# Two of three passes of the split fp32 products as bf16, read with a stride of two from the fp32 words

### What does this kernel compute?

```python
# _L0_cond_ref: att = softmax(MLP(cond)); agg_w = att-weighted sum of 8 kernels [64, 64] per batch
out = jnp.einsum('boi,bih->boh', agg_w, x) + agg_b[:, :, None]
# _L0_ffn_ref: top-16 of 64 experts, rank 16 each
scores = xf @ Wr.T                         # then top_k, softmax of the top, scattered into G
h = jnp.einsum('nd,krd->nkr', xf, A)
out = jnp.einsum('nkr,kdr->nd', h * G[:, :, None], B) * SCALING
# _L1_cond_ref: grouped convolution, 9 taps, 4 groups, 64 channels, plus context and bias
out = lax.conv_general_dilated(x, weight, ..., padding=[(4, 4)], feature_group_count=4)
# _L1_ffn_ref
y = jnp.einsum('bsk,nk->bsn', x, qw.astype(jnp.float32) * sw) + bias
# the whole
x = x + L0_ffn(L0_cond(x));  x = x + L1_ffn(L1_cond(x))
```

### What does the change do?

A helper `upper` views a float32r tile as bf16 and takes the second half-word of each word, which has the word's upper 16 bits (the machine is little-endian); its elements lie two apart. The second pass of the products with A, B and q reads both operands in this way, in place of float32r. The third pass reads the lead in this way, in place of a bf16 copy, and its rest operand as before. In the mixing and the convolution the two leading passes remain one float32r matmul, and only the bf16 matmul's moving operand is read with the stride. The bf16 copies, their semaphores and the waits on them are gone. The order of the second passes changes: in `rest_of` and `project` they stand with the third passes, and in `quantized` all eight `z_hi` matmuls of a half stand ahead of the eight `z_lo` ones. `project` and `quantized` now wait for the lead at their first passes, and for the rest later. A part of the products' low bits is left out, since the upper half is the word cut and not rounded.

```diff
+        def upper(plane):
+            return plane.bitcast(bf16).rearrange("p (n two) -> p n two", two=2)[:, :, 1]
...
-            def hg_round(t, half):
-                cs, ts = slice(half * KH, (half + 1) * KH), slice(t * P, (t + 1) * P)
-                pool.wait_ge(hg_hi_sb, 2 * t + half + 1)
-                pool.tensor_copy(hg_bf[:, cs, ts], hg_hi[:, cs, ts].bitcast(f32)).then_inc(hg_bf_sb, 1)
...
-                act.wait_ge(x_hi_sb, c + 1)
-                act.activation(x_bf[:, c, :], x_hi[:, c, :].bitcast(f32), ACT.Copy).then_inc(x_bf_sb, 1)
...
             def hidden_part(bank, c, t, part, first, final):
-                w, v = (x_hi, x_lo, x_bf)[part], a_lo_of(c) if part == 2 else a_hi[:, c, :]
-                return pe.matmul(ps[:, bank, :], w[:, c, t * P:(t + 1) * P], v,
+                w, v = (x_hi, x_lo, x_hi)[part], (a_hi[:, c, :], upper(a_hi[:, c, :]), a_lo_of(c))[part]
+                w = w[:, c, t * P:(t + 1) * P]
+                if part >= 1:
+                    w = upper(w)
+                return pe.matmul(ps[:, bank, :], w, v,
                                  start=(first and part == 0), stop=(final and part == 2))
...
@@ rest_of
-                    for part in range(2):
-                        hidden_part(P1[t], c, t, part, c == 0, False)
+                    hidden_part(P1[t], c, t, 0, c == 0, False)
                 for c in chunks:
+                    hidden_part(P1[t], c, t, 1, False, False)
                     last = hidden_part(P1[t], c, t, 2, False, c == LC - 1)
...
@@ mixed
-                    last = pe.matmul(ps[:, bank, at:at + P], p_lo[:, t, ks], agg_bf[:, t, :], start=False, stop=True)
+                    last = pe.matmul(ps[:, bank, at:at + P], p_lo[:, t, ks], upper(agg_hl[:, t, 0, :]), start=False, stop=True)
...
@@ project
                     pe.matmul(ps[:, X1[h], :], hg_hi[:, c, ts], b_hi[:, c, hs], start=(c == 0), stop=False)
-                    pe.matmul(ps[:, X1[h], :], hg_lo[:, c, ts], b_hi[:, c, hs], start=False, stop=False)
...
-                    return pe.matmul(ps[:, X1[h], :], hg_bf[:, c, ts], b_lo[:, c, hs], start=False, stop=(c == JC - 1))
+                    pe.matmul(ps[:, X1[h], :], upper(hg_lo[:, c, ts]), upper(b_hi[:, c, hs]), start=False, stop=False)
+                    return pe.matmul(ps[:, X1[h], :], upper(hg_hi[:, c, ts]), b_lo[:, c, hs], start=False, stop=(c == JC - 1))
...
@@ convolve
-                        pe.matmul(ps[:, Z[bt] + g // 2, at:at + P], runs_lo[:, bt * NG + g, s:s + M], taps_bf[:, s, g, :],
+                        pe.matmul(ps[:, Z[bt] + g // 2, at:at + P], runs_lo[:, bt * NG + g, s:s + M], upper(taps[:, s, g, 0, :]),
                                   start=False, stop=False)
...
@@ quantized
                     for c in range(LC):
                         if h == 0 and c % (LC // 2) == 0:
+                            pe.wait_ge(z_hi_sb, 2 * t + c // (LC // 2) + 1)
+                        pe.matmul(ps[:, Y[h], :], z_hi[t % 2][:, c, :], q_hi[:, c, hs], start=(c == 0), stop=False)
+                    for c in range(LC):
+                        if h == 0 and c % (LC // 2) == 0:
                             pe.wait_ge(z_lo_sb, 2 * t + c // (LC // 2) + 1)
-                        for part, w in enumerate((z_hi[t % 2], z_lo[t % 2])):
-                            last = pe.matmul(ps[:, Y[h], :], w[:, c, :], q_hi[:, c, hs],
-                                             start=(c == 0 and part == 0), stop=(c == LC - 1 and part == 1))
+                        last = pe.matmul(ps[:, Y[h], :], upper(z_lo[t % 2][:, c, :]), upper(q_hi[:, c, hs]),
+                                         start=False, stop=(c == LC - 1))
```

More of the change, by code:

```diff
@@ L85, in adaln_ffn_core @@
         xt_end = free[0]
-        hg_bf = sb("hg_bf", [P, JC, ROWS], bf16)
-        x_bf = hg_bf
         late_at = [free[0]]
@@ L93, in adaln_ffn_core @@
         agg_hl = sb("agg_hl", [P, T, 2, P], f32r)
-        agg_bf = sb("agg_bf", [P, T, P], bf16)
         late_end = free[0]
@@ L111, in adaln_ffn_core @@
         taps_end = free[0]
-        taps_bf = sb("taps_bf", [P, NQ, NG, P], bf16)
         runs_at = [free[0]]
@@ L218, in adaln_ffn_core @@
         soft, soft_exp, att_sb, att_own_sb = sem("soft"), sem("soft_exp"), sem("att_sb"), sem("att_own_sb")
-        x_hi_sb, x_lo_sb, x_bf_sb = sem("x_hi_sb"), sem("x_lo_sb"), sem("x_bf_sb")
+        x_hi_sb, x_lo_sb = sem("x_hi_sb"), sem("x_lo_sb")
         a0_hi_sb, a1_hi_sb, a0_lo_sb, a1_lo_sb = sem("a0_hi_sb"), sem("a1_hi_sb"), sem("a0_lo_sb"), sem("a1_lo_sb")
@@ L222, in adaln_ffn_core @@
         mix_step, agg_w_sb, agg_hi_sb, agg_lo_sb = sem("mix_step"), sem("agg_w_sb"), sem("agg_hi_sb"), sem("agg_lo_sb")
-        agg_bf_sb = sem("agg_bf_sb")
         ones_r_sb, bias_hi_sb, bias_lo_sb = sem("ones_r_sb"), sem("bias_hi_sb"), sem("bias_lo_sb")
@@ L232, in adaln_ffn_core @@
         b_hi_sb, b_lo_sb, q_sb = sem("b_hi_sb"), sem("b_lo_sb"), sem("q_sb")
-        taps_hi_sb, taps_lo_sb, taps_bf_sb = sem("taps_hi_sb"), sem("taps_lo_sb"), sem("taps_bf_sb")
+        taps_hi_sb, taps_lo_sb = sem("taps_hi_sb"), sem("taps_lo_sb")
         h_ps, h_lead, h_sum, hg_sb = sem("h_ps"), sem("h_lead"), sem("h_sum"), sem("hg_sb")
-        hg_hi_sb, hg_lo_sb, hg_bf_sb = sem("hg_hi_sb"), sem("hg_lo_sb"), sem("hg_bf_sb")
+        hg_hi_sb, hg_lo_sb = sem("hg_hi_sb"), sem("hg_lo_sb")
         x1_ps, x1_ph_sb, x1_sb, x1_bias = sem("x1_ps"), sem("x1_ph_sb"), sem("x1_sb"), sem("x1_bias")
@@ L397, in _ @@
             for t in range(T):
[L398 to L402, removed]
+                add_bias(t)
         @block.scalar
@@ L444, in agg_lead @@
                 act.activation(agg_hl[:, t, 0, :], agg_w[:, t, :], ACT.Copy).then_inc(agg_hi_sb, 1)
-                act.wait_ge(agg_hi_sb, t + 1)
-                act.activation(agg_bf[:, t, :], agg_hl[:, t, 0, :].bitcast(f32), ACT.Copy).then_inc(agg_bf_sb, 1)
             def b_lead(n):
@@ L550, in _ @@
             act.activation(taps[:, :, :, 0, :], taps_raw[:, :, :, :], ACT.Copy).then_inc(taps_hi_sb, 1)
-            act.wait_ge(taps_hi_sb, 1)
-            act.activation(taps_bf[:, :, :, :], taps[:, :, :, 0, :].bitcast(f32), ACT.Copy).then_inc(taps_bf_sb, 1)
             act.wait_ge(p_ps, 2 * T)
@@ L882, in step @@
                     else:
-                        pe.wait_ge(x_bf_sb, c + 1)
                         pe.wait_ge(a0_lo_sb, c + 1)
@@ L941, in project @@
                         if h == 0 and c % KH == 0:
-                            pe.wait_ge(hg_lo_sb, 2 * t + c // KH + 1)
+                            pe.wait_ge(hg_hi_sb, 2 * t + c // KH + 1)
                         if h == 0 and t == 0:
@@ L947, in project @@
                         if h == 0:
-                            pe.wait_ge(hg_bf_sb, 2 * t + 2)
+                            pe.wait_ge(hg_lo_sb, 2 * t + 2)
                         for c in range(JC):
@@ L952, in project @@
                 if t == 0:
-                    pe.wait_ge(hg_bf_sb, 2)
+                    pe.wait_ge(hg_lo_sb, 2)
                     for h in range(2):
@@ L1061, in _ @@
             pe.wait_ge(agg_lo_sb, T)
-            pe.wait_ge(agg_bf_sb, T)
             pe.wait_ge(p_lo_sb, T + 1)
@@ L1082, in _ @@
             pe.wait_ge(taps_lo_sb, 1)
-            pe.wait_ge(taps_bf_sb, 1)
             pe.wait_ge(h_sum, 8)
```

### Where does the old version spend its time?

One profiled execution on the slowest core, in us unless ns is written; L12 is line 12 of the kernel. 1 busy time (PEld: TensorE's weight loads), 2 busy tenths in 40 slices (PEclk: granted clock), 3 DMA queues, 4 the chain that ended last, 5 costly groups with the idle time before them and its releaser, 6 DMA issues.

```text
span 162.0 us, 2116 instructions; the slowest of 8 cores (159.1 to 162.0 us)
## 1 busy us (share of the span) xinstructions
PE 154.7 (96%) x779; PEld 112.0 (69%) x779; DVE 120.7 (75%) x219; ACT 70.1 (43%) x121; POOL 20.6 (13%) x20
## 2 busy tenths in 40 slices
PE   6799999999999999699999999999999999999992
PEld 2265766776776767388486686687768798888880
DVE  1271599997899888699996599978939878978211
ACT  3794499599769807302947504102300502302000
POOL 2000030000000000041441534232005000000000
PEclk9999999999999999999999999999999999999999
DMA  3999999999446999697079472082064053030311
GB/s 87 262 332 317 340 339 337 340 301 367 155 136 172 346 300 338 171 245 308 0 160 390 132 172 60 8 192 59 5 125 133 1 129 132 19 115 0 129 65 65
DMA packets 16332, 29.48 MB, mean 182 GB/s; under 512 B 1218, under 2 KB 9538, under 8 KB 16322
## 3 DMA queue, kind: packets, MB, share of 16 engines
q1 hardware_dynamic: 16322, 29.35, 59.0%
HBM read 25.15 MB, written 4.20 MB: 181 GB/s over the span
## 4 chain that ended last, share of the span: by engine, by line
PE 92%; DMA 4%; ACT 1%; DVE 1%; issue 0%; SPq 0%
PE ps L872 29%; PE ps L997 18%; PE ps L930 9%; PE ps L931 9%; PE ps L935 9%; PE ps L970 5%; DMA slot<-xa 4%; PE ps L918 3%; PE ps L975 2%; PE ps L907 2%; PE ps L920 1%; PE ps L1047 1%; PE ps L1056 1%; PE ps L1017 1%; PE ps L1057 1%; DVE xb L700 0%
## 5 line engine op out<-in xcount | busy, mean ns | idle before, releaser
L930 PE MATMUL ps<-b_hi,hg_hi 128*128 128x512 f32 x64 | 25.8, 403 | 0.0
L997 PE MATMUL ps<-q_hi,z_lo 128*128 128x512 f32 x64 | 25.2, 394 | 0.0
L997 PE MATMUL ps<-q_hi,z_hi 128*128 128x512 f32 x64 | 25.0, 391 | 0.0
L931 PE MATMUL ps<-b_hi,hg_lo 128*128 128x512 f32 x64 | 25.0, 390 | 0.0
L872 PE MATMUL ps<-a_hi,x_hi 128*128 128x512 f32 x64 | 23.7, 433 | 0.6 <-ACT a_hi L418 0.6
L872 PE MATMUL ps<-a_hi,x_lo 128*128 128x512 f32 x64 | 22.0, 406 | 0.0
L481 ACT ACTIVATE z_hi<-z 128x512 fp32r<-128x512 f32 x8 | 4.6, 624 | 39.0 <-DVE z L686 39.0
L872 PE MATMUL ps<-a_lo,hg_bf 128*128 128x512 bf16 x64 | 17.0, 397 | 0.0
L386 POOL CAST hg_bf<-hg_hi 128x512 bf16<-128x512 f32 x8 | 8.8, 1127 | 57.3 <-DMA bias_bc<-bias 44.1
L872 PEld LDWEIGHTS ps<-a_hi,x_hi 128*128 128x128 f32 x64 | 12.5, 200 | 4.5 <-ACT a_hi L418 1.5
L935 PE MATMUL ps<-b_lo,hg_bf 128*128 128x512 bf16 x64 | 15.0, 380 | 0.0
(11 more groups left out here) (131 smaller groups left out, 265.6 us busy)
## 6 DMA issues: line engine op xcount, KB each, us to landing
raw<-q SPq DMA_DIRECT2D x8, 512.0 KB, 6.4
slot<-xa SPq DMA_DIRECT2D x7, 512.0 KB, 9.9
slot<-an SPq DMA_DIRECT2D x4, 512.0 KB, 15.6
slot<-b SPq DMA_DIRECT2D x4, 512.0 KB, 14.9
raw<-an SPq DMA_DIRECT2D x4, 512.0 KB, 10.3
raw<-b SPq DMA_DIRECT2D x4, 512.0 KB, 4.5
xb<-x SPq DMA_DIRECT2D x4, 512.0 KB, 8.3
x_phases<-x_ph SPq DMA_DIRECT2D x4, 512.0 KB, 4.2
```

Source lines behind the costliest of these rows:

```text
L930: pe.matmul(ps[:, X1[h], :], hg_hi[:, c, ts], b_hi[:, c, hs], start=(c == 0), stop=False)
L931: pe.matmul(ps[:, X1[h], :], hg_lo[:, c, ts], b_hi[:, c, hs], start=False, stop=False)
L997: last = pe.matmul(ps[:, Y[h], :], w[:, c, :], q_hi[:, c, hs], start=(c == 0 and part == 0), stop=(c == LC - 1 and part == 1))
```

### How fast was the old version?

| | before |
|---|---|
| median of 3 runs | 163.75 us |
| lowest run | 163.37 us |
| the profiled execution's own time | 163.74 us |
| its span on the slowest core | 162.0 us (cores 159.1 to 162.0) |
| TensorE matmul busy | 154.7 us, 96%, 779 instructions |
| TensorE weight load busy | 112.0 us, 69% |
| VectorE busy | 120.7 us, 75% |
| ScalarE busy | 70.1 us, 43% |
| GpSimd busy | 20.6 us, 13% |
| chain that ended last, by engine | TensorE 92%, DMA 4%, ScalarE 1%, VectorE 1% |

### What did the forecast say?

TensorE's issue rate was taken to bound the kernel, its matmuls busy for 96% of the span. From 163.75 us, 1.9 less for bf16 and 0.4 more for format changes gave 162.2; it predicted 162.3 us, range 160.8 to 165.2.

### What happened to the run time?

New time over old: 0.9929, so faster.

The changed kernel is a little faster: the ratio to the kernel before is 0.9929, with a 95% interval of 0.9906 to 0.9952. On the 163.7 us of before that is 1.2 us less (0.8 to 1.5), or about 162.5 us. Both kernels also have executions of 183 to 186 us, in which the cores of one or both dies show a granted clock near 0.83, and the ratio leaves these out. The profiled execution of the changed kernel is longer, 164.73 us: its slowest core, core 4, reached the logits after 17.1 us where the others took 14.1 to 15.7, and later lost 1.6 us to a lowered clock. The table is of core 6, the core that the page of before shows; its clock stayed at 1.00 in both.

What follows compares the result with a forecast made beforehand.

Steps and rivals of the forecast that it cites:

- What ScalarE and GpSimd are spared buys nothing at the end: Whole kernel: the removed copies feed neither of TensorE's two main waits, so only the pace of the matmuls counts.
- p and its rest are made after the last matmul with A: At the 1.5 us wait: p and its rest follow rest_of's last matmul, so the removed copies do not feed it.
- Nearly all of its waiting: TensorE's waits for other engines: nearly all is 1.5 us for the rest of p and 0.6 us at the start.
- A moving row read in steps of a word ... no loss: Strided bf16 moving operands: they cover the same words float32r reads at 0.227 us, so no loss is expected.
- 192 x 0.010 = 1.9 us: Products with A, B and q: 64 matmuls each become bf16, 0.217 us instead of 0.227, 1.9 us less.
- The changes of format: Product with q: eight added changes between float32r and bf16, about 0.05 us each, cost 0.4 us.
- The strided weight load: bf16 weights: 98 ns packed may become 188 ns, time about 165 us; slower still, 20 ns in 320 matmuls, 170 us.

### Why the prediction came near, and for the wrong reasons

The forecast was 1.5 us less, 162.3 us; measured were 1.2 us less (ratio 0.9929, 0.9906 to 0.9952), which is about 162.5 us. All of the forecast's gain was to come from the pace of the matmuls, and none from the engines that are spared copies. In the traces, measured as TensorE's way from the first logit matmul to VectorE's last addition, the gain was 0.90 us, of which four spared copies gave 0.59 and all the rest of the change 0.31. The matmuls' gain was put too high and that of the copies at nothing, and that the two errors nearly cancelled is luck.

- **The main cause.** About two thirds of the gain that the traces show, 0.59 of 0.90 us, is the removal of four copies of `agg_hl` to bf16 on ScalarE, 0.3 us each. The last of them stood just ahead of ScalarE's copy to `sc_t`, for which TensorE waited. With only these four put back into the changed kernel, and nobody to read them, TensorE's way went from 141.03 to 141.62 us. Before the change it was 141.93. The other 0.31 us is what is left of two larger effects of the matmuls, told below.
- **"What ScalarE and GpSimd are spared buys nothing at the end": wrong.** It rested on the list of TensorE's matmul waits, which names no wait for `sc_t`. The wait was in the weight loads' rows: 0.5 us idle, put down to "issue", with the load starting 0.07 us after the copy to `sc_t` ended. The matmul row hides it, as a matmul's modelled end (0.39 us for one that is issued every 0.217) covers the gap. A second such wait, for `s_pre`, followed 4 us later. The premise that p and its rest are made after the last matmul with A was wrong as well: ScalarE made the first half of p from 40.46 us on, and `s_pre` stood behind it. For the eight copies of x the step was right: with them back as well, TensorE's way stayed at 141.62. No run puts GpSimd's copies back alone; with them gone and the second passes still float32r, the part with the product with B, which read them, was not shorter (53.38 us against 53.21).
- **"Nearly all of its waiting" is two waits: incomplete.** The list has two more, 1.5 us for a filler tile and 0.4 us for `h_mlp`. Both stand ahead of the first matmul with A, are the same after the change, and cost the forecast nothing.
- **"A moving row read in steps of a word ... no loss": wrong in what it was taken for.** The read is as fast as a float32r read, which is just the loss: a bf16 matmul of 512 columns with a strided moving operand took 1.82/8 = 0.228 us, a float32r one 7.26/32 = 0.227, a packed bf16 one 1.74/8 = 0.2175. The forecast's term of 192 x 0.010 = 1.9 us counted the format, and what pays is the packed moving operand. With the copies gone in both, the way was 141.68 us with the second passes in float32r and 141.03 with them in bf16 and in the new order, so the whole conversion was worth 0.65 us. With 160 of the second passes on a packed bf16 operand it became 1.22 us shorter still. The Trainium skill, "SBUF — State Buffer", section "Door 1: The DMA port swizzle", says that accesses that stay in a 16-byte line run at full bandwidth and puts the free stride of bf16 at up to 8 elements; a stride of two cost 0.010 us in 0.217 here, so for TensorE's moving operand the measurement decides against it.
- **The changes of format: over-sized.** Eight more of them in the product with q were put at 0.4 us, against a gain of 0.64 there. With the strided operand the 128 matmuls with q took 29.38 us against 29.47, so neither the gain nor the charge came in its size. With a packed operand the way from the first matmul with q to the end fell by 0.56 us, where 0.64 were expected.
- **The strided weight load: the doubt was needless.** It might have fallen to 188 ns; it is 97 to 98 ns, as packed. The Trainium skill, "TensorE: Matmul & The Clock Gate", section "Weight-path perf modes — Fast Weight Load (FWL) and DoubleRow", says that a load of 128 weights that are not fp32 reads 32 bits at a time, packed or strided. The times of the loads here agree: 97 to 98 ns either way for bf16, and 188 for float32r. The weight loads' busy time fell by 18.7 us (112.0 to 93.3 on core 6), and nothing shows that this bought time, as most of a load lies behind the matmul before it.
- **What is left.** The kernel before with the copies gone and the third passes of the change, but the second passes still float32r, was only 0.25 us shorter (141.68 against 141.93). If the copies of agg are worth 0.59 us there too, about 0.34 us was lost beside them: its parts with project and with the convolution and q were 0.17 and 0.09 us longer than before the change. That the strided moving operands of the convolution and the mixing make all of it was argued from the rows and not tried alone. The difference between 0.90 us in the traces and 1.2 in the times lies within the interval (0.8 to 1.5). Two things that differ from core to core, and that no run ties to the change, are larger than it: from the first matmul with A to the logits a core takes 6.0 to 8.7 us, and where the clock is lowered after the wait for `p_lo`, it costs a core about 1.6 us.

### What carries over to other kernels?

When TensorE looks busy, look at the idle time of its weight loads too. Half a microsecond put down to "issue" ahead of the first load of a product, with an operand's copy ending just before, was a wait for that copy here, and the engine that ended it was busy for only 43% of the span. bf16 that was read out of 32-bit words kept the pace of the wider words as a moving operand (0.228 us), while as weights it loaded as fast as packed (97 to 98 ns). So give the strided view to the weights and keep the moving operand packed. Removing work from an engine paid only ahead of an operand that is just in time: 4 copies of 0.3 us gave 0.59 us, and 8 of 0.6 us gave nothing.

### What did the runs show of the hardware that was not expected?

- The pace of a matmul depends on how its moving operand lies in SBUF: 512 bf16 elements packed take 0.2175 us, two apart 0.228 us, and 512 float32r elements 0.227 us. A weight load of 128x128 takes 97 to 98 ns as bf16, packed or two apart, and 188 ns as float32r.
- After TensorE's 1.5 us wait for `p_lo`, some cores had their clock lowered and others not, in the kernel before and in the changed one alike. On core 4 of the changed kernel the granted clock was 1.00 up to 66 us, and then (stretch, length, busy time and count of the matmuls, weight loads, VectorE, ScalarE and GpSimd, granted clock, DMA share, GB/s):

```profile
66.00:70.00 4.00, 2.62 (x17) 2.23 (x18) 3.45 (x4) 1.46 (x2) 0.00 (x0) 0.85 0.86 174
70.00:74.00 4.00, 4.00 (x15) 3.19 (x15) 4.00 (x12) 0.00 (x0) 0.00 (x0) 0.72 0.91 251
74.00:78.00 4.00, 3.92 (x19) 1.85 (x19) 3.63 (x5) 3.46 (x5) 0.00 (x0) 1.00 0.76 298
```

The means of 0.85 and 0.72 are mixtures of the two levels, 1.2 and 2.4 GHz. On this core the way from the first matmul of mixing of row tile 1 to the first product with q took 56.79 us, and 55.21 on the cores that kept the clock.
